# The routed experts of a mixture-of-experts block: tiles of 128 rows become jobs of 320 or 256 rows, with the hidden layer made already transposed

**Profile.** One profiled execution on the slowest core, in us unless ns is written; L12 is line 12 of the kernel. 1 busy time (PEld: TensorE's weight loads), 2 busy tenths in 40 slices (PEclk: granted clock), 3 DMA queues, 4 the chain that ended last, 5 costly groups with the idle time before them and its releaser, 6 DMA issues. The chain is left out here.

```text
span 1534.6 us, 25594 instructions
## 1 busy us (share of the span) xinstructions
PE 1500.0 (98%) x9970; PEld 1211.9 (79%) x9971; DVE 730.9 (48%) x1216; ACT 708.7 (46%) x1195; POOL 705.7 (46%) x559
## 2 busy tenths in 40 slices
PE   8999999999999999999999999989999999999997
PEld 6678888888888888888888888865567778888886
DVE  5124533532731822733543453393466555567552
ACT  3244543543634544453454453343566454454531
POOL 3112931851752572491392194066521116688651
PEclk9999999999999999999999999999999999999999
DMA  6111041022104103104104103106100086567522
GB/s 219 62 56 48 16 132 35 29 90 70 35 31 130 35 29 107 59 12 121 63 1 132 35 29 96 57 14 236 42 28 29 28 286 174 146 196 201 150 37 37
DMA packets 57606, 127.84 MB, mean 83 GB/s; under 512 B 7136, under 2 KB 11296, under 8 KB 57504
## 3 DMA queue, kind: packets, MB, share of 16 engines
q1 hardware_dynamic: 48832, 109.81, 22.2%
q0 software_dynamic: 4304, 8.44, 2.9%
q10 hardware_dynamic: 4368, 8.18, 1.8%
HBM read 94.22 MB, written 33.24 MB: 83 GB/s over the span
## 5 line engine op out<-in xcount | busy, mean ns | idle before, releaser
L307 POOL TENSOR_TENSOR ctx_l<-stage,ctx_h 128x1024 fp32r<-128x1024 f32 x62 | 147.4, 2399 | 481.5 <-ACT ctx_h L693 481.5
L374 PE MATMUL pair_ps<-ctx_h,wk 128*128 128x512 f32 x1024 | 331.2, 394 | 0.0
L374 PE MATMUL pair_ps<-wv,ctx_h 128*128 128x512 f32 x992 | 312.2, 396 | 0.4 <-POOL ctx_l L307 0.4
L801 DVE TENSOR_TENSOR s_top<-ps_s,s_top 128x512 f32<-128x512 f32 x192 | 121.2, 684 | 339.2 <-ACT s L662 339.2
L374 PEld LDWEIGHTS pair_ps<-ctx_h,wk 128*128 128x128 f32 x1024 | 192.2, 188 | 42.7 <-issue 1.2
L374 PEld LDWEIGHTS pair_ps<-wv,ctx_h 128*128 128x128 f32 x992 | 181.3, 188 | 42.4 <-POOL ctx_l L307 0.8
L374 PE MATMUL pair_ps<-ctx_l,wk 128*128 128x512 f32 x512 | 199.5, 390 | 0.0
L644 ACT ACTIVATE vt<-pair_ps 128x512 f32<-128x512 f32 x126 | 75.2, 598 | 267.3 <-PE pair_ps L374 206.1
L374 PE MATMUL pair_ps<-wv,ctx_l 128*128 128x512 f32 x496 | 193.6, 390 | 0.0
L662 ACT ACTIVATE s<-ps_s 128x512 f32<-128x512 f32 x256 | 133.0, 602 | 60.6 <-PE ps_s L438 36.7
L637 ACT ACTIVATE kT<-pair_ps 128x512 f32<-128x512 f32 x128 | 76.6, 598 | 177.2 <-PE pair_ps L374 177.2
(11 more groups left out here) (306 smaller groups left out, 2361.5 us busy)
## 6 DMA issues: line engine op xcount, KB each, us to landing
stage<-in_ctx_dram SPq DMA_DIRECT2D x63, 512.0 KB, 4.1
rows_scratch<-bo SPq DMA_DIRECT2D x66, 258.5 KB, 4.7
raw_u<-in_up_dram SPq DMA_DIRECT2D x32, 512.0 KB, 3.5
stage<-in_down_dram SPq DMA_DIRECT2D x16, 512.0 KB, 4.0
raw_e<-in_down_dram SPq DMA_DIRECT2D x16, 512.0 KB, 3.9
bo<-rows_scratch ACTq DMA_DIRECT2D x22, 258.5 KB, 3.0
s<-in_x_dram SPq DMA_DIRECT2D x2, 1024.0 KB, 10.6
q_scratch<-s SPq DMA_DIRECT2D x2, 1024.0 KB, 4.5
```

The lines of the kernel that those rows point to most:

```text
L307: nc.gpsimd.tensor_tensor(lo, raw, hi, ALU.subtract).then_inc(done, 1)
L374: mm = nc.tensor.matmul(out, w(c), m(c), start=(c + k == 0), stop=(c == DC - 1 and k == 2))
L801: ins = nc.vector.tensor_tensor(top[:, p, e], bank, top[:, p, e], ALU.max)
```

**Timings so far.**

| | us |
|---|---|
| median of 3 runs | 1538.42 (1536.82 to 1538.68) |
| the profiled execution, its own time | 1536.5 |
| its span, first to last instruction | 1534.6 |
| TensorE busy in the span | 1500.0 (98%) |
| VectorE, ScalarE, GpSimd busy | 730.9, 708.7, 705.7 |

**Computes.**

```python
probs = jax.nn.softmax(xt @ Wg, axis=-1)
topv, topi = jax.lax.top_k(probs, TOP_K)
topv = topv / jnp.sum(topv, axis=-1, keepdims=True)
cw = jnp.zeros((T, E), x.dtype).at[jnp.arange(T)[:, None], topi].set(topv)
h = _gelu(jnp.einsum('td,edf->tef', xt, Wu))
y = jnp.einsum('tef,efd->ted', h, Wd)
moe = jnp.einsum('ted,te->td', y, cw)
shared = _gelu(xt @ W1) @ W2
return (shared + moe).reshape(B, S, D)
```

**Change tried.** Each expert's rows are now taken in jobs. An expert with more than 256 rows gets jobs of 320 rows (`LONG`), one with 256 or fewer a job of 256 (`SHORT`). The tables list the long jobs first and then the short ones; with the row counts above that is 5 long and 3 short jobs.

In a job the up product is turned round: the up weights are the stationary operand (128 hidden features at a time) and the transposed rows of the whole job the moving one, 320 or 256 columns. The hidden layer comes out transposed, so it is not transposed any more. Gelu is applied in place in PSUM, in a ring of four banks (`ring`), and then rounded to `gl_h` and subtracted to `gl_l`. The down product keeps its form: stationary pieces of 128 rows, moving down weights of 512 columns, two pieces for a short job and three for a long one, the third of which overlaps the second by 64 rows. The next job's rows are always loaded, transposed, rounded and subtracted as three tiles, between the up and the down product. There is one set of weight buffers for the jobs (set 1); what was set 0 holds the job's rows and hidden layer. VectorE makes the remainders of the up weights and GpSimd those of the down weights. SP loads the first job's weights only when the tables are done. `ROWS` grows from 66 to 83.

```diff
-MAX_TILES = B * T // P + 2 * B * T // P + 2 * E
-REGION = B * T // P
-ROWS = E * REGION + 2
+SHORT, LONG, TILES = 256, 320, 3
+MAX_JOBS = 24
+REGION = 4 * LONG // P
+ROWS = E * REGION + TILES
...
+        rT_h = hu0[:, 0:2, :].rearrange("p a n -> p (a n)")[:, 0:DC * LONG].rearrange("p (c t) -> p c t", c=DC)
+        rT_l = hu0[:, 2:4, :].rearrange("p a n -> p (a n)")[:, 0:DC * LONG].rearrange("p (c t) -> p c t", c=DC)
+        gl_h = hd0[:, :, 0:LONG]
+        gl_l = ld0[:, :, 0:LONG]
+        row = xn3[:, 0:TILES, :]
+        y = [xn3[:, TILES + k, 0:D] for k in range(TILES)]
+        rows_flat = rows_dram.rearrange("n p d -> (n p) d")
...
+        ring = [up_ps[:, 0, :], up_ps[:, 1, :]] + [ps[:, :, :].rearrange("p c t -> p (c t)") for ps in (rowT_ps, rank_ps)]
+        turned = [total_ps] + [up_ps[:, n, :].rearrange("p (c t) -> p c t", c=DC) for n in range(2)]
+        sent = [down_ps[:, :]] + [gT_ps[:, n].rearrange("p f t -> p (f t)") for n in range(NH)]
...
+        def load_row(eng, q):
+
+            at = eng.value_load(place_i[0:1, bass.ds(q, 1)], min_val=0, max_val=E * REGION * P)
+            eng.dma_start(row[:, 0:2, :], rows_flat[bass.ds(at, 2 * P), :].rearrange("(k p) d -> p k d", p=P)) \
+                .then_inc(row_in, 16)
+            eng.dma_start(row[:, 2, :], rows_flat[bass.ds(at + (LONG - P), P), :]).then_inc(row_in, 16)
...
         def _(sp):
-            def load_raw(s):
-
-                for i in range(CH):
-                    sp.wait_ge(lo_done, CH * (s - 1) + i + 1)
-                    sp.dma_start(raw_part(i, False), weight_source(up_ap[s], down_ap[s], i)) \
-                        .then_inc(raw_in[i], 16)
+            def load_weight(q, i, e):
+                ap = up_ap[bass.ds(e, 1), i * P:(i + 1) * P, :].rearrange("o p n -> (o p) n") if i < DC else \
+                    down_ap[bass.ds(e, 1), 2 * (i - DC) * P:2 * (i - DC + 1) * P, :].rearrange("o (f p) n -> p (o f) n", p=P)
+                sp.dma_start(wraw_part(i, False), ap).then_inc(raw_in[i], 16)
...
-            load_raw(1)
             for t in range(EARLY):
                 store_out(t)
+            sp.wait_ge(tables_done, 1)
+            e = chosen_expert(1)
+            for i in range(DC):
+                load_weight(1, i, e)
             sp.wait_ge(added, 16 * 2 * NT)
-            sp.dma_start(row[:, :], rows_dram[0]).then_inc(row_in, 16)
-            load_raw(2)
+            load_row(sp, 1)
+            for i in range(DC, CH):
+                load_weight(1, i, e)
...
+            between, end = bounds(sp)
+            with sp.Fori(1, end) as q:
+                e = chosen_expert(q + 1)
+                for i in range(CH):
+                    await_low(sp, q, i)
+                    load_weight(q + 1, i, e)
...
+            def weights_rest(q, i):
+                pool.wait_ge(wh_done, q * CH + (i + 1))
+                nc.gpsimd.tensor_tensor(weight_chunk(wu_l, wd_l, i), wraw_part(i), weight_chunk(wu_h, wd_h, i),
+                                        ALU.subtract).then_inc(wl_down, 1)
...
+            def add_rows(q):
+
+                for k in range(TILES):
+                    pool.wait_ge(jadded[k], q * 16)
+                for k in range(TILES):
+                    pool.wait_ge(jy_done, q * TILES + (k + 1 + TILES))
+                    nc.gpsimd.tensor_tensor(hold[:, bass.ds(q * TILES + k, 1)], hold[:, 0:1], hold[:, 0:1], ALU.add)
+                    add_tile(k)
...
             pool.wait_ge(out_stored, 16 * NT)
...
+            with pool.Fori(1, end) as q:
+                for i in range(DC, CH):
+                    weights_rest(q, i)
+                add_rows(q)
...
+                if t + 1 == NT:
+                    pe.wait_ge(tables_done, 1)
+                    turn_job(1, range(TILES))
...
+            def job(q, wide):
+
+                for f in range(FC):
+                    out = ring[f % 4][:, 0:wide]
+                    cols = slice(f * P, (f + 1) * P)
+                    if f >= 4:
+                        pe.wait_ge(jl_done, q * FC + (f - 3))
+                    elif f >= 2:
+                        pe.wait_ge(jl_done, q * FC)
+                    if f == 0:
+                        pe.wait_ge(jrowh_done, q * TILES + TILES)
...
+                    for c in range(DC):
+                        if f == 0:
+                            pe.wait_ge(wh_done, q * CH + (c + 1))
+                        nc.tensor.matmul(out, wu_h[:, c, cols], rT_h[:, c, 0:wide], start=(c == 0), stop=False)
+                        nc.tensor.matmul(out, wu_h[:, c, cols], rT_l[:, c, 0:wide], start=False, stop=False)
+                    for c in range(DC):
+                        if f == 0:
+                            await_low(pe, q, c)
+                        mm = nc.tensor.matmul(out, wu_l[:, c, cols], rT_h[:, c, 0:wide], start=False, stop=(c == DC - 1))
+                    mm.then_inc(jup_done, 1)
+                turn_job(q + 1, range(TILES), lambda k: pe.wait_ge(jl_done, q * FC + (4 + k)) if k else None)
+                tiles = -(-wide // P)
+                for k in range(tiles):
+                    rows = slice(k * P, (k + 1) * P) if k < 2 else slice(LONG - P, LONG)
+                    pe.wait_ge(jy_done, q * TILES + (k + 1))
+                    if k == 0:
+                        for f in range(FC):
+                            if f % 2 == 0:
+                                pe.wait_ge(wh_done, q * CH + (DC + f // 2 + 1))
+                            pe.wait_ge(jh_done, q * FC + (f + 1))
+                            nc.tensor.matmul(sent[k], gl_h[:, f, rows], wd_h[:, f, :], start=(f == 0), stop=False)
+                        for f in range(FC):
+                            pe.wait_ge(jl_done, q * FC + (f + 1))
+                            nc.tensor.matmul(sent[k], gl_l[:, f, rows], wd_h[:, f, :], start=False, stop=False)
+                        for f in range(FC):
+                            if f % 2 == 0:
+                                await_low(pe, q, DC + f // 2)
+                            mm = nc.tensor.matmul(sent[k], gl_h[:, f, rows], wd_l[:, f, :], start=False, stop=(f == FC - 1))
...
+                    mm.then_inc(jdown_done, 1 if k < tiles - 1 else 1 + TILES - tiles)
...
+            with pe.Fori(1, between) as q:
+                job(q, LONG)
+            with pe.Fori(between, end) as q:
+                job(q, SHORT)
...
+            def round_weights(q, i):
+                act.wait_ge(raw_in[i], q * 16 + 16)
+                nc.scalar.activation(weight_chunk(wu_h, wd_h, i), wraw_part(i), ACT.Copy).then_inc(wh_done, 1)
...
+            def job(q, wide):
+
+                act.wait_ge(tag_taken, q + 1)
+                load_row(act, q + 1)
+                for f in range(FC):
+                    up = ring[f % 4][:, 0:wide]
+                    act.wait_ge(jup_done, q * FC + (f + 1))
+                    nc.scalar.activation(up, up, ACT.Gelu).then_inc(jgelu_done, 1)
+                    act.wait_ge(jgelu_done, q * FC + (f + 1))
+                    nc.scalar.activation(gl_h[:, f, 0:wide], up, ACT.Copy).then_inc(jh_done, 1)
+                    if f < 4:
+                        if f < 3:
+                            act.wait_ge(wd_free, q * 3 + (f + 1))
+                        else:
+                            act.wait_ge(jdown_done, q * TILES)
+                        round_weights(q, DC + f)
+                round_rows(q + 1)
+                for i in range(DC):
+                    round_weights(q + 1, i)
...
-            tile(EARLY)
-            round_weights(1, None)
-            for t in range(EARLY + 1, NT):
-                if t + 1 == NT:
-                    act.wait_ge(where_done, 1)
-                tile(t)
...
+            for t in range(EARLY, NT):
+                shared(t)
+                if t + 2 == NT:
+                    for i in range(2):
+                        round_weights(1, i)
+            for i in range(2, DC):
+                round_weights(1, i)
+            round_rows(1)
...
+            with act.Fori(1, between) as q:
+                job(q, LONG)
+            with act.Fori(between, end) as q:
+                job(q, SHORT)
...
+            def weights_rest(q, i):
+                dve.wait_ge(wh_done, q * CH + (i + 1))
+                nc.vector.tensor_tensor(weight_chunk(wu_l, wd_l, i), wraw_part(i), weight_chunk(wu_h, wd_h, i),
+                                        ALU.subtract).then_inc(wl_up, 1)
...
+            def finish(q):
+
+                dve.wait_ge(tag_taken, q + 1)
+                for k in range(TILES):
+                    dve.wait_ge(jdown_done, q * TILES + (k + 1))
+                    dve.wait_ge(jadded[k], q * 16)
+                    nc.vector.tensor_copy(target[:, k:k + 1], token[:, bass.ds(q, 1), k:k + 1].rearrange("p o k -> p (o k)"))
+                    nc.vector.tensor_scalar(y[k], sent[k], weight[:, bass.ds(q, 1), k:k + 1].rearrange("p o k -> p (o k)"),
```

(63 more changed lines are left out.)

341 lines of the change are left out of this document (179 added, 162 removed).

**Forecast.** The routed part was taken as bound by TensorE's issue. TensorE's work 32.1 less start 6.5, end 1.5 and job changes 1.6 gave 22.5 us saved, a median of 1516 us, range 1508 to 1524 (chance 0.70).

**After the run.** The kernel now needs 1.5% less time.

The changed kernel takes 1514.81 us (median of four runs, 1512.57 to 1515.83) against 1538.35 before (1536.82 to 1538.68): a ratio of 0.9847, 95% interval 0.983 to 0.9864, 23.5 us faster. The profiled execution took 1515.11 with a span of 1513.3 us, 21.3 less than the 1534.6 of before.

A forecast was written before the change was run, and what follows sets the result against it.

The forecast's parts named there:

- TensorE's work: Routed part: up product, down product and transposes take 232.6 us in place of 264.7, 32.1 us less (21.7 to 34.5).
- the job changes: Routed part: waits at eight job changes add 1.6 us (0 to 5).
- Loads as the limit: Up product: weight loads could cost short jobs 3.2 us more; taken to stay just under both matmul prices, sum 102.6 us.
- rival 1: Up product: weight loads not hidden behind short matmuls; 60 ns exposed costs 46 us, 1562; chance 0.04, partly so 0.10.
- the bounds of 0.158 and 0.129: Up product: upper prices in us of a matmul of 320 and 256 columns, if a weight load holds it.
- ScalarE: Jobs' up product: gelu and copy pairs of about 0.87 and 0.98 us stay hidden, with 2 us to spare.
- VectorE and GpSimd: Jobs' weight remainders: the two engines' runs do not meet, margins 1.7 to 4.4 us, no cost.
- rival 2: Jobs' weight remainders: the lock makes both runs one line, 2 to 3 us in 8 jobs, 1532 to 1540; chance 0.07.
- The start: Stage start: later weights delay tile 7's gelu, TensorE idles, clock may drop, transposes added; loss 5.2 to 8.2, taken 6.5 us.
- The end: After the last matmul: a short last job puts one more scaling and add in the way, 1.5 us (1 to 2).
- rival 4: Stage start costs nothing more than its transposes, and loads hide fully: 1505 to 1508 us; chance 0.05.
- Zeros: SP's issue of zeros: 17 more pieces, 0.67 us each; next context load leaves at 223.7, wanted at 242.52, so hidden.

The follow-up runs named there:

- the run with the gelu first: Changed kernel with ScalarE doing tile 7's gelu ahead of the first job's weight chunks: 1510.91 us, ratio 0.9831 to the kernel before.

**Why the prediction was right, and where it missed.**

- **TensorE's work, with the job changes:** 30.5 us forecast, 31.0 measured, by terms that partly cancel, so that the half microsecond between them is luck. The up product costs 5 x 14.08 + 3 x 11.51 = 104.9 us (forecast 102.6), the down product 504 x 0.2343 = 118.1 (117.4). What is left for transposes and job changes is 10.7 (12.6 + 1.6): the changes cost nothing. Against the kernel before, by the prediction's own reading of it (33.0 for transposes, 115.8 for each product), some 22 us of the gain are transposes that are gone, 11 the up product, and the down product gives 2 back, as all of it reads from set 1 now.
- **Loads as the limit (rival 1):** out, but nearer than the earlier trace rows let it look: 0.008 us under the 256-column price lies the floor. The reading of the earlier trace rows was wrong: 1.03 / 8 = 0.129 counts in the last matmul's duration, and the distance is 0.11. So the row is no ground for the bounds of 0.158 and 0.129, nor for the 3.2 us that short jobs would pay by it.
- **ScalarE:** hidden. The last copy of a short job ends 12.5 us after its start, as forecast; pairs took 0.79 and 0.90 us in place of 0.87 and 0.98.
- **VectorE and GpSimd (rival 2):** out as a cost, but one step missed: the two runs do meet. In the first short job GpSimd's run lies at 3.5 to 13.1 us, in the other two at 5.1 to 15.1 (forecast 5 to 14.9), and VectorE's at 14.7 to 19.4 or 19.6 (15.6 to 19.7). In those two its first subtraction was held and took 1.49 and 1.52 us; the 36 have a median of 1220 ns. Still VectorE's run ended over 4 us before TensorE asked for it. Moving all to either engine left the jobs' length as it was, but for 0.7 us of the last one with GpSimd.
- **The start:** 7.6 us, forecast 6.5 out of 5.2 to 8.2; rival 4's cheap start is out. The idle time of 3.67 us (4.1) and its cause are shown by moving the gelu, and the first job's twelve transposes cost 0.8 us more than the four of before (1.1). The mis-sized term is the clock: its drop cost 2.9 us (0.9 in the transposes of the hidden rows, 2.0 in the first 16 down matmuls) of the 3 that I allowed, and I took about 1.3.
- **The end:** 0.7 us in place of 1.5. The last add comes 3.9 us behind the last matmul (2.0 in the earlier trace rows), as said, but 1.6 us after it GpSimd saw it land, 3.1 before; that this add only has rows to drop may be why, which was not tried.
- **Zeros:** hidden. SP's twelve pieces take 7.58 us, and ScalarE takes the next context chunk at 242.02, no later than in the earlier trace rows.

That four banks are needed was not a term of the sum, and without it half of the gain would be gone.

**What to carry to other kernels.**

Where TensorE's issue bounds a stage, look first for work that a turned product makes needless: the transposes were over two thirds of the routed part's gain here. With the weights stationary a matmul's price then went by its moving rows from 320 to 256 (0.147 to 0.120 us), down to a floor of 0.11; cut jobs to fit the data above it, as below it (224 or 128 rows) fewer rows bring nothing more. Count what an in-order engine must wait for ahead of the work that another engine needs: a rounding that waits for a load cost the start more than any arithmetic. Idle time can be paid a second time in the clock: 3.67 us cost 2.9 more in the changed kernel, while 3.09 us in the run with the gelu first cost nothing more.

**What was not expected of the hardware.**

A moving operand of 512 columns costs 0.2343, 0.2332 or 0.2266 us by its address alone: 224 bytes, 0 or 64 bytes behind a multiple of 256. Up matmuls of 256 columns went from 0.120 to 0.118 us when the weights they load stood at a multiple of 256. And a VectorE operation of three columns was held for 13.00 us over six GpSimd instructions, where others in the same run waited for one.
